# Weights of each later stage loaded and split inside the stage in front of it, and the first loads in another order

**Profiler page.** The page is one execution under the profiler, slowest core; times in us unless marked ns, Lnnn a source line. Parts: engine busy times, 40 slices in busy tenths (PEclk is TensorE's granted clock), DMA queues, the critical chain, the costliest instruction groups (busy, mean ns, idle before and its releaser), DMA issues. The chain is left out here.

```text
span 3337.4 us, 77256 instructions
## 1 busy us (share of the span) xinstructions
PE 3127.1 (94%) x29189; PEld 2102.4 (63%) x29189; DVE 2341.9 (70%) x6791; ACT 2011.8 (60%) x3726; POOL 1316.3 (39%) x1252
## 2 busy tenths in 40 slices
PE   4999999999999949999999948999999999999996
PEld 2666666666666526666666626676676776677764
DVE  5888888888888835555555535777777777777773
ACT  2666656666666535655555515666676666666764
POOL 0455555555555523443444311333333333333333
PEclk9999999999999969999999969999999999999998
DMA  3444444444444311111111123444444444444431
GB/s 119 133 135 140 140 134 136 139 141 134 134 140 140 98 67 39 51 39 52 51 51 51 39 94 112 129 135 132 128 135 130 134 133 128 128 130 136 132 121 46
DMA packets 291038, 365.93 MB, mean 110 GB/s; under 512 B 31713, under 2 KB 199521, under 8 KB 290657
## 3 DMA queue, kind: packets, MB, share of 16 engines
q1 hardware_dynamic: 289216, 359.25, 34.9%
q10 hardware_dynamic: 1440, 1.65, 0.2%
HBM read 242.29 MB, written 118.49 MB: 108 GB/s over the span
## 5 line engine op out<-in xcount | busy, mean ns | idle before, releaser
L1816 ACT ACTIVATE b_prob<-b_score_t 128x512 f32<-128x512 f32 x512 | 304.1, 594 | 372.6 <-PE b_score_t L2093 366.7
L2006 DVE CUSTOM_DVE_ANT_0 b_junk<-b_score,b_mask 128x256 bf16<-128x256 f32 x1024 | 390.4, 418 | 189.3 <-issue 182.9
L2424 DVE TENSOR_TENSOR f_gl<-f_act,f_gh 128x512 f16<-128x512 f32 x256 | 244.5, 956 | 288.3 <-ACT f_act L2354 288.3
L1883 POOL TENSOR_TENSOR b_nw_root<-b_nw_var,b_minus_halves 128x2 f32<-128x2 f32 x128 | 89.9, 702 | 847.8 <-DVE b_nw_neg_mean L1956 847.8
L1361 DVE TENSOR_TENSOR a_linked<-a_prob,a_mask 128x1024 f32<-128x1024 f32 x256 | 356.2, 1392 | 2.8 <-ACT a_prob L1188 2.7
L2349 ACT ACTIVATE f_gh<-f_up,f_b 128x512 f16<-128x512 f32 x256 | 175.5, 686 | 278.5 <-PE f_up L2465 278.4
L1188 ACT ACTIVATE a_prob<-a_score_t 128x1024 f32<-128x1024 f32 x256 | 259.5, 1014 | 109.3 <-PE a_score_t L1439 102.7
L1354 DVE TENSOR_REDUCE a_neg_max<-a_score 128x4 f32<-128x1024 f32 x256 | 306.9, 1199 | 4.8 <-PE a_score L1452 4.7
L1822 ACT ACTIVATE b_score_t<-b_score_t 128x512 f32<-128x512 f32 x512 | 303.2, 592 | 0.3 <-PE b_score_t L2102 0.3
L2463 PE MATMUL f_down<-f_w,f_gh 128*128 128x256 f16 x1024 | 279.1, 273 | 1.0 <-DVE f_gl L2424 1.0
L2464 PE MATMUL f_down<-f_w,f_gh 128*128 128x256 f16 x1024 | 279.1, 273 | 0.0
(11 more groups left out here) (232 smaller groups left out, 8969.0 us busy)
## 6 DMA issues: line engine op xcount, KB each, us to landing
a_stack<-qk_scratch SPq DMA_DIRECT2D x384, 128.0 KB, 2.7
b_stack<-qk_scratch SPq DMA_DIRECT2D x384, 128.0 KB, 2.9
qk_scratch<-a_qk SPq DMA_DIRECT2D x64, 512.0 KB, 2.8
qk_scratch<-b_qk SPq DMA_DIRECT2D x64, 512.0 KB, 2.9
a_x_sb<-x_t SPq DMA_DIRECT2D x64, 256.0 KB, 2.9
a_adj_sb<-adj_t SPq DMA_DIRECT2D x64, 256.0 KB, 3.0
a_res<-x_nodes SPq DMA_DIRECT2D x64, 256.0 KB, 3.1
after_attention<-a_z_out SPq DMA_DIRECT2D x64, 256.0 KB, 2.1
```

The lines of the kernel that those rows point to most:

```text
L1816: nc.scalar.activation(prob[:, he], score_t[s][:].rearrange("p t n -> p (t n)"), ACT.Exp, scale=ALPHA).then_inc(exp_done, 1)
L2006: last = nc.vector.tensor_tensor_reduce(junk[:, s, it], score[s][:, it], mask[:, i, it], -1.0, 3e38, ALU.add, ALU.min, neg_max[:, i, col:c ...
L2424: nc.vector.tensor_tensor(gl[:, bu[1] % 2, f], act32[:, f % 2], gh[:, bu[1] % 2, f], ALU.subtract).then_inc(low_done, 1)
```

**Old kernel.**

- time, median of 3 runs: 3339.35 us
- profiled execution, its own time: 3339.18 us
- span of its trace: 3337.4 us
- TensorE busy: 3127.1 us (94%)
- VectorE busy: 2341.9 us (70%)
- ScalarE busy: 2011.8 us (60%)
- GpSimd busy: 1316.3 us (39%)
- mean granted TensorE clock: 0.978 of full speed

**Reference program.**

```python
# layer 0 (per head; r runs over 4 relations, adj == r selects them)
q, k = heads(x @ Wq + bq), heads(x @ Wk + bk)
attn = softmax(q @ k.T / sqrt(32))
o    = sum(((attn * (adj == r)) @ heads(x @ Wv[r] + bv[r])) for r in range(4))
x1   = layernorm(x + o @ Wo + bo, g1, beta1)
x2   = layernorm(x1 + gelu(x1 @ W1 + b1) @ W2 + b2, g2, beta2)      # W1 256x1024, W2 1024x256
# layer 1
e    = leaky_relu(heads(x2 @ Wq1) @ heads(x2 @ Wk1).T, 0.2)
h    = layernorm(softmax(where(adj > 0, e, NEG)) @ heads(x2 @ Wv1), g1, b1)
out  = layernorm(concat([h, x2]) @ Wffn.T, g2, b2) + x2
```

**Change tried.** At the top, x of the first graph is queued second, behind Wq. TensorE no longer waits for the whole preparation: q waits for Wq's halves, k for Wk's, the values for Wv's, the output for Wo's, and the splits of Wv and Wo move into the second step. The fill of `stack` moves from VectorE to GpSimd in both attentions. The feed-forward's W1 and W2 are loaded into the first attention's staging tile from its fourth step on, and split in its last steps (the pipeline drains from step B on, B = 64). The second attention's five weights and its constants are loaded and split inside the feed-forward. `ident` is loaded once. The diff, cut to its core:

```diff
@@ attention_first, sync
-            for n, (dst, src) in enumerate(wlist):          # Wq, Wk, Wo
-                sp.dma_start(stage[:, n], ...).then_inc(w_loaded[n], 16)
-            for r in range(2):
-                sp.dma_start(stage_n[...], w["Wv"][r]...).then_inc(w_loaded[3], 16)
+            sp.dma_start(stage[:, 0], w["Wq"]...).then_inc(w_loaded[0], 16)
+            sp.dma_start(x_sb[:, 0], rows(x_in, (0, 0))).then_inc(x_loaded[0], 16)
+            sp.dma_start(stage[:, 1], w["Wk"]...).then_inc(w_loaded[1], 16)
+            for r in range(2):
+                sp.dma_start(stage_n[...], w["Wv"][r]...).then_inc(w_loaded[3], 16)
+            sp.dma_start(stage[:, 2], w["Wo"]...).then_inc(w_loaded[2], 16)
...
+                    if number(t) == 3 and h == 0:
+                        sp.wait_ge(ready, 4)
+                        sp.dma_start(stage_f..., wf["W1"]...).then_inc(ffn_loaded, 16)
+                    if number(t) == B + 2 and h == 4:
+                        sp.wait_ge(ffn_low, 1)
+                        sp.dma_start(stage_f..., wf["W2"]...).then_inc(ffn_loaded, 16)
@@ attention_first, scalar
-            (ident, vrow, vcol, bias_n loads; Wq, Wk, Wo, Wv copies; wait for consts_in and PREP)
+            act.wait_ge(warm, 1)
+            nc.scalar.activation(warmed[:], minus_half[:], ACT.Copy)
+            (vcol, bias_n loads)
+            act.wait_ge(halved, 1)
+            nc.scalar.activation(wq[:, 0], stage[:, 0], ACT.Copy).then_inc(split_h, 1)
+            act.wait_ge(x_loaded[0], 16)
+            nc.scalar.activation(xh[:, 0], x_sb[:, 0], ACT.Copy).then_inc(xh_ready, 1)
+            act.wait_ge(w_loaded[1], 16)
+            nc.scalar.activation(wk[:, 0], stage[:, 1], ACT.Copy).then_inc(split_h, 1)
+            (ident, vrow, f_vrow, f_b1 loads)
...
+                    if number(t) == 1 and h == 1:
+                        (copies of Wv and Wo)
+                    if number(t) in (B + 1, B + 4) and h == 7:
+                        part = number(t) > B + 1
+                        act.wait_ge(ffn_loaded, 32 if part else 16)
+                        nc.scalar.activation((w2 if part else w1)[:, 0]..., stage_f, ACT.Copy).then_inc(ffn_high, 1)
@@ attention_first, gpsimd
-            pool.wait_ge(prep, PREP)
+                    if number(t) == 0 and h == 6:
+                        pool.wait_ge(xl_ready, 1)
+                        nc.gpsimd.memset(stack[KQ:P, :, 1], SHIFT).then_inc(stack_set, 1)
@@ attention_first, vector
-            (all splits, all constants, stack's fill; wait for PREP)
+            (constants; Wq scaled and split, Wk split; wait for PREP and ready >= 2)
...
+                    if number(t) == 1 and h == 1:
+                        (Wv[1] - Wv[0], bias likewise, Wv's low half; waits for consts_in >= 80)
+                    if number(t) == 1 and h == 5:
+                        (Wo's low half)
+                    if (number(t), h) in ((B + 2, 1), (B + 5, 2)):
+                        part = number(t) > B + 2
+                        dve.wait_ge(ffn_high, 1 + part)
+                        ww = w2 if part else w1
+                        nc.vector.tensor_tensor(ww[:, 1]..., stage_f, ww[:, 0]..., ALU.subtract).then_inc(ffn_low, 1)
@@ attention_first, tensor
-            pe.wait_ge(prep, PREP)
+                            if number(bp) == 0:                 # before q, k
+                                pe.wait_ge(ready, j + 1)
+                            if number(bp) == 0 and tile == 0:   # before the values
+                                pe.wait_ge(ready, 3)
@@ feed_forward
-            (loads and splits of W1, W2; loads of ident, vrow, b1; TensorE waits for stage_used >= 2)
+            (scalar: loads of late vcol, vrow; vector: late constants, shift_wide)
+                if number(t) == 2:                              # sync
+                    for n, (dst, src) in enumerate(wlist):
+                        sp.dma_start(stage[:, n], ...).then_inc(w_loaded[n], 16)
+                    if f == 6 and 0 <= number(t) - SPLIT < len(wlist):          # scalar, SPLIT = 6
+                        nc.scalar.activation(wlist[n][0][:, 0], stage[:, n], ACT.Copy).then_inc(split_h, 1)
+                    if f == 6 and 1 <= number(t) - SPLIT <= len(wlist):         # vector
+                        nc.vector.tensor_tensor(wlist[n][0][:, 1], stage[:, n], wlist[n][0][:, 0], ALU.subtract)
+                    if f == 6 and number(t) == SPLIT - 2:                       # tensor
+                        for d in range(DC):
+                            last = nc.tensor.matmul(turn[0][:, 0:D], shift_wide[:, d], stage[:, HEADS_W, d], ...)
@@ attention_second
-            (loads and splits of the five weights, constants, out_row's matmul; waits for PREP on all engines)
+            nc.gpsimd.memset(stack[KQ:P, :, 1], SHIFT).then_inc(stack_set, 1)
```

More of the change, by code:

```diff
@@ L979, in sem @@
             return sems[-1]
-        stage = sb("stage", [P, 3, DC, D], F32)
-        stage_n = sb("stage_n", [P, DC, 2 * D], F32)
+        stage = sb("stage", [P, 5, DC, D], F32)
+        stage_n = stage[:, 3:5].rearrange("p r c n -> p (r c n)").rearrange("p (c n) -> p c n", c=DC)
+        stage_f = stage[:, 0:4].rearrange("p r c n -> p (r c n)")
         wq = sb("wq", [P, 2, DC, D], F16)
@@ L1038, in attention_first @@
         w_loaded = [sem(f"w_loaded{i}") for i in range(4)]
-        stage_used = sem("stage_used")
+        halved = sem("halved")
+        warm = sem("warm")
+        columns_in = sem("columns_in")
+        ready = sem("ready")
+        stack_set = sem("stack_set")
+        ffn_loaded = sem("ffn_loaded")
+        ffn_high = sem("ffn_high")
+        ffn_low = sem("ffn_low")
         consts_in = sem("consts_in")
@@ L1165, in _ @@
         def _(act):
-            act.dma_start(ident[:], consts["ident"]).then_inc(consts_in, 16)
-            act.dma_start(vrow[:], w["vrow"].unsqueeze(0).to_broadcast([P, 3, D])).then_inc(consts_in, 16)
[L1168 to L1179, removed]
+            act.wait_ge(warm, 1)
+            nc.scalar.activation(warmed[:], minus_half[:], ACT.Copy)
+            act.dma_start(vcol[:], w["vcol"]).then_inc(columns_in, 16)
+            act.dma_start(bias_n[:], w["bias_n"][:, 0:2 * D].to_broadcast([P, 2 * D])).then_inc(consts_in, 16)
+            act.wait_ge(halved, 1)
[4 more added lines that the diff above has]
+            nc.scalar.activation(wk[:, 0], stage[:, 1], ACT.Copy).then_inc(split_h, 1)
+            act.dma_start(ident[:], shared["ident_in"]).then_inc(consts_in, 16)
+            act.dma_start(vrow[:], w["vrow"].unsqueeze(0).to_broadcast([P, 3, D])).then_inc(consts_in, 16)
+            act.dma_start(shared["f_vrow"][:], wf["f_vrow"].unsqueeze(0).to_broadcast([P, 3, D])).then_inc(consts_in, 16)
+            act.dma_start(shared["f_b1"][:], wf["f_b1"]).then_inc(consts_in, 16)
             def step(t):
@@ L1199, in step @@
                             last.then_inc(qk_high, 1)
-                    if bx := due(t, h, "xh"):
+                    if number(t) == 1 and h == 1:
+                        act.wait_ge(halved, 2)
+                        nc.scalar.activation(wn[:, 0], stage_n, ACT.Copy).then_inc(split_h, 1)
+                        act.wait_ge(w_loaded[2], 16)
+                        nc.scalar.activation(wo[:, 0], stage[:, 2], ACT.Copy).then_inc(split_h, 1)
+                    if number(t) in (B + 1, B + 4) and h == 7:
+                        part = number(t) > B + 1
+                        act.wait_ge(ffn_loaded, 32 if part else 16)
+                        nc.scalar.activation((w2 if part else w1)[:, 0].rearrange("p c n -> p (c n)"), stage_f, ACT.Copy).then_inc(ffn_high, 1)
+                    bx = due(t, h, "xh")
+                    if bx and number(bx) > 0:
                         act.wait_ge(x_loaded[bx[1] % XS], uses(bx, XS) * 16)
@@ L1262, in _ @@
         def _(pool):
-            pool.wait_ge(prep, PREP)
             def step(t):
                 for h in range(H):
+                    if number(t) == 0 and h == 6:
+                        pool.wait_ge(xl_ready, 1)
+                        nc.gpsimd.memset(stack[KQ:P, :, 1], SHIFT).then_inc(stack_set, 1)
+                        pool.wait_ge(stack_set, 1)
+                    if number(t) == 1 and h == 7:
+                        pool.wait_ge(prep, PREP)
+                        pool.wait_ge(consts_in, 80)
                     if bf := due(t, h, "hl"):
@@ L1313, in _ @@
         def _(dve):
[L1314 to L1322, removed]
+            nc.vector.memset(minus_half[:], -0.5).then_inc(warm, 1)
             nc.vector.memset(minus_halves[:], -0.5)
@@ L1325, in _ @@
             nc.vector.memset(edge_total[:], 0.0)
-            nc.vector.memset(minus_half[:], -0.5)
             nc.vector.memset(neg_max[:], 0.0)
             nc.vector.memset(pick[:], 0.0).then_inc(prep, 1)
[L1329 to L1333, removed]
+            dve.wait_ge(w_loaded[0], 16)
```

(109 more changed lines are left out.)

66 lines of the change are left out of this document (45 added, 21 removed).

**Predicted.** At its three beginnings the kernel was taken as bound by TensorE waiting for weights loaded and split in turn, not engine rate or bandwidth. 16 + 15 + 13 - 5 = 39 us off 3339 gave 3300 us, range 3290 to 3312.

**After the run.** Run time went down by 1.2%.

The changed kernel takes 3300.3 us (median of four runs, 3295.9 to 3305.4) against 3338.9 us for the kernel before: a ratio of 0.9884, 95% interval 0.9867 to 0.9901, or 38.6 us gained. Four more runs in another set gave 3302.7 us and again 0.9884 (0.9869 to 0.9899).

What follows compares the result with a forecast made beforehand.

Steps and rivals of the forecast that it cites:

- Savings there carry through to the end nearly one for one.: Three stage beginnings: pipelines fill along a chain of latencies, so an earlier TensorE start moves all that follows.
- forecast were 16: First attention's start: x queued second, q's matmuls at about 9 us, value weights' halves by 17.5, not 34; 16 us gained.
- TensorE waits for weights to be loaded and split one after another.: Kernel's three beginnings: this wait, not an engine's rate or bandwidth, is the bound; at the top TensorE starts at 25.98 us.
- Feed-forward, 15 us.: Feed-forward's beginning: with only x to wait for, TensorE starts at about 1209.5 us instead of 1224.67; 15 us gained.
- Second attention, 13 us.: Second attention's beginning: 16.3 us from first issue to TensorE shrink to about 3.3 with x in front; 13 us gained.
- Given back, 4 to 5 us.: First attention's drain: two 2.29 us splits, the second all on the path, the first perhaps 1.5; feed-forward's extra matmuls about 1.
- should end before the first shifted scores need it: First attention's start: the 6.9 us stack fill, moved to GpSimd, ends before the first shifted scores need it.
- A worse interleaving: Attention batches: new start order costs 0.4 us in each of 128, 51 us against 39 gained: 3351 us; chance of slower 0.02.

**Why the prediction was right in its sum and partly wrong in its terms.**

The forecast was 3300 us, 3290 to 3312, and faster; measured were 3300.3 us against 3338.9. The main causes of the 38.6 us are two earlier starts and one alignment. With the first attention's new start alone the kernel ran at 0.9943 of the time before (17.8 us), with W1 and W2 alone prepared a stage early at 0.9974 (6.9 us), and 64 unused bytes per partition that put the second attention's buffers on multiples of 256 bytes, as the whole change happens to do, saved 13.2 us. That was measured beside the same kernel without these bytes, one whose only change was the third part, the second attention's weights prepared inside the feed-forward. This third part gave 0.9994 alone, and 0.9998 in a second set: nothing measurable. The three gains sum to 38 us; each has an interval of several us, so the agreement is not exact.

That the sum fell on the measured time is luck. When the second attention's first q projection ran, the changed kernel was 27.9 us ahead (28.4 in a second profile), where the forecast's terms add up to 39; the rest came from the second attention itself, for which no term stood.

- **"Savings there carry through to the end nearly one for one."** This held only in part. At the top it held as long as nothing else was in the way: TensorE started 18.0 us earlier (7.98 instead of 25.98 us, against 9 forecast), its first value projection 16.6 us earlier (17.41 instead of 33.96, close to the 17.5 and 34 of the forecast), and with the new start alone the first finished output was 17.2 us ahead and the run 17.8 us shorter; forecast were 16. In the whole change the first output was only 13.3 us ahead. The 1 MB load of W1, placed in the fourth step, runs while the pipeline fills, and the next transfer waited 3.3 us for a small store instead of 1.7; with the load moved to the 21st step the first output was 18.6 us ahead. The forecast had put this load at nothing. Nor did the savings carry through in the second attention: its start 10.0 us earlier, 6 to 7 us after what the feed-forward gave back, gave no measurable gain when it was the only change (0.9994 and 0.9998), and why stays open.
- **"TensorE waits for weights to be loaded and split one after another."** At the top only half the story: the splits had ended by 14.13 us, and VectorE's fill of the stack, from 16.40 to 23.28, then held up x's high half and with it TensorE. Moving the fill to GpSimd is therefore a part of the gain beside the order of the loads; how much of it was not tried apart.
- **Feed-forward, 15 us.** Right: its first matmul came 21.4 us earlier, after a first attention that ended 7.0 us earlier: 14.4 us.
- **Second attention, 13 us.** Mis-sized: its first q projection gained 10.0 us (27.9 ahead, after a feed-forward that ended 17.9 ahead). TensorE's first transposes gained 11.5 us, but VectorE then converts the adjacency, 1.71 us, before the low half of x.
- **Given back, 4 to 5 us.** About half of what it was. The drain of the first attention cost 6.8 us in one profile and 3.6 in another; W2's low half, 2.28 us between the last sum and its statistics, is visibly all on the path, as foreseen. The feed-forward lost 3.5 us, not 1: 1.10 us for the extra matmuls, 1.14 us of waiting for the low half of x in front of them, and 1.3 us more of the same wait at its beginning (3.9 instead of 2.6). This is the row of the extra matmuls:

```profile
1288.20 1.10 PE L2509 MATMUL f_turn<-f_stage,f_shift_wide 128*128 128x256 f32 x4 [1.14 <-DVE f_xl L2453]
```

- **The fill on GpSimd "should end before the first shifted scores need it".** Right: it ended at 14.82, and TensorE's first shifted scores ran at 49.24.
- **"A worse interleaving" as the way to slower.** It did not come. The second attention did move, but to the better: in two profiles of the changed kernel it gained 5.9 and 9.4 us between its first q projection and its end. The alignment of its buffers separates short from long: over eleven profiles of nine kernels it took 1362.5 to 1371.0 us with the stacks on a multiple of 256 bytes and 1376.8 to 1382.0 with them 192 above. This made up for the larger givings back and the smaller starts.

The Trainium skill, page "DMA: Bandwidth & Descriptors", section "How a descriptor splits into AXI transactions", says that a descriptor which does not begin on a multiple of 256 bytes fetches unused bytes that still cost beats. The trace agrees in direction: at 131 GB/s the DMA engines were busy 0.44 of the second attention with buffers 192 bytes above such a multiple and 0.42 with buffers on it.

**What to carry to other kernels.**

A new or removed buffer moves all buffers allocated behind it: look at the start addresses of those that DMA reads and writes, modulo 256, before crediting a change with a gain or a loss in a stage whose code it doesn't touch. Here the load that prepares a later stage was free in the steady state but not while a pipeline of small round trips filled (the first output 5.2 us later), nor was its split free while the pipeline drained (3.6 to 6.8 us). Terms of opposite sign can hide behind a right sum; parts run alone show them.

**What the runs showed of the hardware that was not expected.**

Alignment shows in both directions. In the first attention the changed kernel moved the buffers off: the stacks begin at byte 87,328 of a partition, 32 above a multiple of 256, where they began at 67,840, a multiple. Over 960 us of it, the kernel before and then the kernel after (busy time and number of instructions of TensorE, its weight loads, VectorE, ScalarE and GpSimd; then granted clock, share of the DMA engines busy, GB/s):

```profile
120.00:1080.00 960.00, 941.65 (x10010) 599.28 (x10009) 834.07 (x1315) 585.95 (x1093) 516.39 (x492) 1.00 0.44 137
```

```profile
120.00:1080.00 960.00, 941.95 (x10007) 599.33 (x10007) 833.05 (x1316) 586.01 (x1096) 515.02 (x493) 1.00 0.47 137
```

The same 137 GB/s cost 0.47 of the DMA engines instead of 0.44, and the stacks' median landing went from 2.7 to 3.0 us. In the other kernels the share was 0.47 wherever these buffers lie 32 above, and 0.44 to 0.46 where they lie on a multiple. It cost no time that shows: the changed kernel's outputs stayed 13.3 to 14.1 us ahead until the drain. TensorE waits there for the stacks only 0.7 us (before) and 1.5 us (after) in 1,000 us. In the second attention it waits for them 23.0 to 26.5 us when they lie off the multiple, and there the time moved by some 12 us. That this wait is what makes the difference is not shown: with the 64 bytes it fell by only 0.9 us.
